# Expert tiles in two waves: the first dispatch inside the last batch's attention

## Chip, cores and metric

One NeuronCore of a Trainium2 chip runs the whole kernel. The time is the device time of one execution in microseconds (us). Engines: PE is TensorE, DVE VectorE, ACT ScalarE, POOL GpSimd, SP SyncE. All arithmetic is float32.

## What is computed

```python
# 8 batches of 512 tokens, width 256; "layernorm" without names has no gain or bias
x = x + cross_attention(layernorm(x), ctx)     # 16 heads, 64 keys, softmax kept on the top 32
# second block
h  = layernorm(x)
h1 = h + self_attention(layernorm(h; g1, b1)) @ wo + bo    # 16 heads of 16, 512 x 512 scores
hn2    = layernorm(h1; g2, b2)
logits = hn2 @ gate_w + gate_b                 # 4096 tokens x 8 experts
idx    = argmax(logits)                        # one expert for each token
y      = relu(hn2 @ w1[idx] + b1[idx]) @ w2[idx] + b2[idx]  # 256 -> 1024 -> 256
out    = x + h1 + y
```

## The kernel before

**Order.** Every engine's queue is written out by hand. Each piece of work is a Python generator that yields a planned time (`due(b, kind, n)` for batch b, from the tables `AT` and `PLACE`) and then issues its instructions; `weave` (L203) merges all generators of an engine by these times. The times are only places in an order: planned time 1240 is about 1057 us in the trace. Waits are semaphores that each piece writes itself, so a piece whose wait isn't met holds everything behind it on its engine.

**Attention.** For each batch the cross-attention (kinds such as sc, tk, av) runs a batch ahead of the self-attention. Of the latter, for each of four groups of four heads (g): first pass, 16 score tiles (`first_pass`, kind fs, into the PSUM banks `fr`, four of them used in turn); ACT's `upper_keys` and DVE's `maxima` (nx, L1247) take the maximum of each row and free the bank; `max_turn` (ct) turns the maxima, SP loads them into `qs`; second pass (`second_pass`, st), ACT's exponentials (`exps`, L1016), values (`heads_out`, L817). After group 3: `out_turn`, `out_proj`, then by block t of 128 tokens the residual `z_rows`, its mean and variance (`z_stats`, `z_moments`), POOL's `z_factors` (L1405 to L1407) and `residual_row` (L1416), ACT's `z_norm` into `row`, PE's `z_turn`, ACT's `z_turned`, PE's `gate` and DVE's `gate_logits` (L1296). SP stores `row` (normalised token beside its residual) into `rows_d` in HBM (`rows_store`, L601).

**Dispatch.** Behind all of that stands a second program block. DVE finds each token's expert (argmax), PE sums the one-hot matrix over tokens (L1591, L1592), DVE scans over the 32 token blocks and over experts, and gets the tile of each expert (39 tiles of 128 slots hold any routing), the list of weight rows and each token's slot. Four masks (`at_row`, L1552) and 32 list matmuls (L1633) turn slots into a list of tokens for each tile. Nearly every step waits for the one before it (`settle`). A tile whose expert is that of the tile two before gets an index out of bounds, so that its weights are not loaded again: tiles go in pairs from the two halves of the list of 40, each half in its own buffer.

**Tiles.** For tile n, q = n % 2: POOL gathers w1, rows and w2 (L1670), PE turns the rows (`turn`, L1599), ACT applies gain and bias (L1646), PE runs layer 1 into two banks (L1609), ACT and DVE make one half of the hidden layer each (L1654, L1573), PE runs layer 2 (L1620), DVE adds the residual (L1565), POOL scatters to `out` (L1688). Layer 1 has two pairs of banks, the turn two banks and layer 2 two banks. PE's order: layer 1 of n + 1, turn of n + 2, layer 2 of n.

```python
def weave(streams):
    waiting = [[next(s), s] for s in streams]
    while waiting:
        first = min(waiting, key=lambda w: w[0])
        place, first[0] = first[0], next(first[1], None)
```

Of the kernel before, what the change touches and what calls it, by code (L numbers as in the profile page):

```python
# [13 lines left out]
P = 128  # L14
# [12 lines left out]
SEGS = ETILES + ETILES % 2  # L27
# [195 lines left out]
RUNS = SEGS // 2  # L223
NROWS = 4


DCON = {}
for _name, _n in (("before", P), ("ones", P), ("order", E), ("steps", TILES), ("starts", SEGS + 1),
                  ("tile", ETILES), ("row", P), ("part", 1), ("token", TILES)):
    DCON[_name] = sum(n for _, n in DCON.values()), _n  # L230
NDCON = sum(n for _, n in DCON.values())


def reads(j, per, count):

    return j * per + count


def program(nc, x, ctxT, maskb, wqT, wk, wv, wo, cols, fwq, fwk, fwv, fwo, bo, gate_w, gate_b,
            w1b, w2b, ident_in, dcon_in, out):  # L240
    ctx = ExitStack()
    with ctx:
# [23 lines left out]
        bias_m = sb("bias_m", [P, B * CK], F32R)  # L266
        mask_u = sb("mask_u", [P, B * CK], U8)
        bo_b = sb("bo_b", [P, DM])
        gb_b = sb("gb_b", [P, E])
        wqT_s = sb("wqT_s", [P, HP, DM])  # L270
        wo_s = sb("wo_s", [P, HP, DM])
# [12 lines left out]


        kbd = sa("kbd", [P, HP, P])
        vbd = sa("vbd", [P, HP, P])
        M = sa("M", [P, KT, H * CK])
        VW = sa("VW", [P, HP, DM])
        xb = sa("xb", [P, NT, DM])  # L290
        xstat = sa("xstat", [P, NT, 6])
        xmv = sa("xmv", [P, NT, 2])
        xr = sa("xr", [P, NT, 2])
        xn = sa("xn", [P, 2, DM])
        xnT = sa("xnT", [P, KT, P])
        top = sa("top", [P, P], F32R)
        s = sa("s", [P, 2, H, CK])
        e = sa("e", [P, H, CK])
        m = sa("m", [P, H, CK])
        nb = sa("nb", [P, H, PAIRS])  # L300
        lo = sa("lo", [P, 2, H, PAIRS])
        nhi = sa("nhi", [P, H, PAIRS])
        mx = sa("mx", [P, 2, H])
        lo17 = sa("lo17", [P, H, 17])
        nh17 = sa("nh17", [P, H, 17])
        merged = sa("merged", [P, H, 17])
        thr = sa("thr", [P, H])
        sums = sa("sums", [P, 2, 2, H])
        den = sa("den", [P, H])
        rden = sa("rden", [P, 2, H])  # L310
        pT = sa("pT", [P, HP * P])
# [7 lines left out]
        yn = sa("yn", [P, DM])  # L319
# [28 lines left out]

        pre_ctx = pt[:, 0, 0:KT, :]
# [8 lines left out]
        xt = xs[2]  # L358
# [3 lines left out]
        ET, EH, EO = fr[0:2], [xs[0], xs[1], fr[2], fr[3]], [xt, ob]  # L362
# [88 lines left out]
        def _(sp):  # L451
# [156 lines left out]
            for q in rows_stored:  # L608
                sp.wait_ge(q, 16 * TILES // 2)
# [847 lines left out]
        def dc(name):  # L1457
            a, n = DCON[name]
            return dcon[:, a:a + n]
# [309 lines left out]
```

## Time and profile before

| | |
|---|---|
| median of 3 runs | 1388.57 us (1384.73 to 1390.09) |
| the profiled execution's own time | 1390.89 us |
| its span in the profile | 1389.1 us |
| PE, DVE, ACT, POOL busy | 92%, 67%, 62%, 46% |
| last gate logits start | 1057.41 us |
| layer 1 of tile 0 starts | 1096.92 us |
| last output add of the tiles | 1380.20 us |

Every view comes from one profiled execution; its times count from the start of the span. The chain of waits lists the work that ended last, followed back by what released each step. A table by stretches gives the busy time of each engine in a stretch, with the granted clock of TensorE (1.00 is 2.4 GHz, 0.50 is 1.2 GHz), the mean busy share of the 16 DMA engines, and GB/s. A timeline lists instructions in order, neighbours of one kind merged, with the idle time before them and its releaser in brackets.

### The profile page before, as it was taken

Reading aid. Unit: us, or ns where it says so; the run is one execution under the profiler, and the core shown is the slowest. Engines: PE = TensorE matmul, PEld = TensorE weight load, DVE = VectorE, ACT = ScalarE, POOL = GpSimd, SP = SyncE. Lnnn points to the kernel's source line nnn. Section 1 sums busy time; section 2 is a strip of 40 time slices with the busy share of each in tenths; the row PEclk is TensorE's granted clock in tenths of the full one; section 3 lists DMA queues with packets and bytes.
Section 4 is the critical chain, followed back from the end, with each engine's and each line's share of the span. In section 5 each row is a group of like instructions: output and inputs, shape, how many; then the busy total and the mean of one; then the engine's idle time right before and its main releaser. Section 6 shows DMA issues by size and latency. Waiting matters only on the chain. (4 is left out here: it accounts for less than half of the span.)

```text
span 1389.1 us, 26833 instructions
## 1 busy us (share of the span) xinstructions
PE 1284.7 (92%) x7138; PEld 924.2 (67%) x7138; DVE 935.5 (67%) x6106; ACT 854.5 (62%) x2061; POOL 641.8 (46%) x777
## 2 busy tenths in 40 slices
PE   7878899999999999999999999999983699999997
PEld 6445566577566666757756765665542699999996
DVE  3886997996998899699799879953434322222221
ACT  2433487787978869788787886976872122222221
POOL 2557444456346255535635535541002355555553
PEclk9998999999999999999999999999996699999999
DMA  5210641554175094356417416428511415331321
GB/s 190 83 62 9 168 91 34 137 119 90 68 163 99 26 187 93 73 114 148 91 63 161 93 39 167 94 62 185 106 39 60 160 54 179 127 109 54 118 81 52
DMA packets 103135, 140.55 MB, mean 101 GB/s; under 512 B 36482, under 2 KB 59656, under 8 KB 100936
## 3 DMA queue, kind: packets, MB, share of 16 engines
q1 hardware_dynamic: 86760, 106.51, 32.7%
q0 software_dynamic: 16224, 32.32, 7.1%
q8 instruction: 58, 0.95, 0.3%
q14 instruction: 93, 0.76, 0.2%
HBM read 161.81 MB, written 46.53 MB: 150 GB/s over the span
## 5 line engine op out<-in xcount | busy, mean ns | idle before, releaser
L1016 ACT ACTIVATE pt<-fr 128x512 f32<-128x512 f32 x512 | 277.1, 618 | 25.4 <-PE fr L616 22.3
L1247 DVE CUSTOM_DVE_ANT_0 over<-fr,over 128x256 f32<-128x256 f32 x512 | 198.0, 418 | 87.7 <-ACT over L1026 80.3
L1026 ACT ACTIVATE over<-fr 128x256 f32<-128x256 f32 x512 | 179.1, 391 | 54.8 <-PE fr L616 50.5
L616 PE MATMUL fr<-qs,ks 128*128 128x512 f32 x512 | 189.2, 452 | 3.7 <-DMA qs<-cT 1.3
L616 PE MATMUL fr<-ks,qs 128*128 128x256 f32 x512 | 171.2, 352 | 8.1 <-DVE nmax L1247 3.8
L1361 POOL TENSOR_TENSOR m<-m,e 128x1024 f32<-128x1024 f32 x32 | 75.8, 2369 | 187.9 <-DVE m L1183 187.9
L616 PEld LDWEIGHTS fr<-qs,ks 128*128 128x128 f32 x512 | 87.1, 188 | 86.7 <-issue 50.5
L616 PE MATMUL fr<-kd,qs 128*128 128x256 f32 x512 | 138.0, 284 | 0.0
L817 PE MATMUL ob<-pt,v 128*32 128x512 f32 x1024 | 136.4, 605 | 0.6 <-ACT pt L1016 0.5
L616 PEld LDWEIGHTS fr<-ks,qs 128*128 128x128 f32 x512 | 98.5, 192 | 43.8 <-DVE nmax L1247 25.0
L616 PE MATMUL xs<-M,xnT 128*128 128x512 f32 x256 | 122.7, 602 | 0.2 <-ACT xnT L875 0.2
L616 PE MATMUL xs<-VW,pT 128*128 128x256 f32 x512 | 119.5, 388 | 1.8 <-issue 1.7
L616 PEld LDWEIGHTS xs<-VW,pT 128*128 128x128 f32 x512 | 98.4, 195 | 16.0 <-issue 2.3
L616 PEld LDWEIGHTS fr<-kd,qs 128*128 128x128 f32 x512 | 99.2, 194 | 8.0 <-issue 4.8
L1160 DVE MAX8 lo<-lo 128x8 f32<-128x32 f32 x512 | 90.2, 176 | 0.0
L1353 POOL TENSOR_TENSOR e<-s,mx 128x1024 f32<-128x1024 f32 x32 | 60.9, 1903 | 63.4 <-issue 36.9
L1670 POOL DMA_INDIRECT w1s<-w1b,weight_list x39 | 40.5, 1039 | 106.6 <-DVE mid L1573 76.9
L1154 DVE MAX8 lo<-lo 128x8 f32<-128x32 f32 x512 | 89.7, 175 | 0.0
L1161 DVE MAX8 nh<-nhi 128x8 f32<-128x32 f32 x512 | 89.5, 175 | 0.0
L1155 DVE MAX8 nh<-nhi 128x8 f32<-128x32 f32 x512 | 89.3, 174 | 0.0
L1158 DVE MATCH_REPLACE8 nhi<-nh,nhi 128x32 f32<-128x32 f32 x512 | 89.0, 174 | 0.0
L1157 DVE MATCH_REPLACE8 lo<-lo 128x32 f32<-128x32 f32 x512 | 88.8, 173 | 0.0
(206 smaller groups left out, 2875.1 us busy)
## 6 DMA issues: line engine op xcount, KB each, us to landing
parts_d<-parts SPq DMA_DIRECT2D x32, 512.0 KB, 4.1
ks<-parts_d SPq DMA_DIRECT2D x128, 128.0 KB, 3.9
qs<-parts_d SPq DMA_DIRECT2D x128, 128.0 KB, 4.2
xy_d<-xy SPq DMA_DIRECT2D x32, 256.0 KB, 3.7
kd<-diff_d SPq DMA_DIRECT2D x128, 64.0 KB, 4.1
xyf<-xy_d SPq DMA_DIRECT2D x32, 256.0 KB, 4.0
rows_d<-row SPq DMA_DIRECT2D x32, 256.0 KB, 3.3
diff_d<-diff SPq DMA_DIRECT2D x16, 256.0 KB, 2.3
```

Source lines behind the costliest of these rows:

```text
L616: return pe.matmul(o, l, r, start=first, stop=last)
L817: ins = pe.matmul(ob[VC * h:VC * h + VC, :], v32[:, t, 4 * g + h, :], pt[:, t % 2, h, :], start=(t == 0), stop=(t == NT - 1))
L1016: act.activation(pt[:, t % 2, h, :], fr_bank(b, "st", 16 * g + n)[:, :], ACT.Exp, scale=D ** -0.5)\
L1026: act.activation(over[:, (16 * g + n + 64 * b) % NREL, :], fr_bank(b, "fs", 16 * g + n)[:, S // 2:S], ACT.Relu)\
L1154: v.max(lo17[:, h, 1:9], lv[:, h, :])
L1155: ins = v.max(nh17[:, h, 0:8], nv[:, h, :])
L1157: v.match_replace(lv[:, h, :], lo17[:, h, 1:9], lv[:, h, :], -BIG)
L1158: ins = v.match_replace(nv[:, h, :], nh17[:, h, 0:8], nv[:, h, :], -BIG)
L1160: v.max(lo17[:, h, 9:17], lv[:, h, :])
L1161: ins = v.max(nh17[:, h, 8:16], nv[:, h, :])
L1247: v.tensor_tensor_reduce(rest, fr_bank(b, "fs", 16 * g + n)[:, 0:S // 2], rest, 1.0, -BIG, ALU.add, ALU.max, nmax[:, g % 2, 4 * h + t:4 * ...
L1361: gp.tensor_tensor(m[:, :, :], m[:, :, :], e[:, :, :], ALU.mult).then_inc(em_ready, 1)
```

## The change

The expert tiles are split into two waves. Seven batches (3584 tokens) fill at least 21 whole tiles, whatever the routing; these are wave one, and only whole tiles are in it. What is left over of the seven batches and all of the last batch go into the 18 tiles of wave two. The total stays at 39. There is no second program block any more: everything is woven into the queues of the first.

- The first dispatch (28 token blocks) is cut into 30 pieces on DVE, placed from planned time 1117.5 on; its counts on PE at 1129; seven masks of 512 elements (`at_row` now has five buffers of four blocks) from 1160, 2.3 apart, and on PE four list matmuls for each, 9.5 later; the token list at 1184.5. POOL gathers the weights of tiles 0 and 1 at 1148, the first rows at 1186. The constants `dcon` are loaded in the last batch.
- Tiles have planned slots of 7.4 from 1243 on, behind the last gate matmul (1240.6). The turn of tile 0 stands at 1239.3, ACT's copy of it at 1239.8, between the last `z_norm` and the last `z_turned` (1241.0).
- The second dispatch (32 blocks) is woven into slots 5 to 12, its masks and list matmuls into slots 13 to 16.
- Layer 1 has one pair of banks (xs0, xs1), the turn one (xs2), layer 2 one (ob); lists use the rest. Semaphores count tiles instead of pairs. PE's order in a slot: layer 1 of n, turn of n + 1, layer 2 of n - 1.
- Buffers of the cross-attention share their SBUF with those of dispatch and tiles.
- For the last batch POOL's `z_factors` and `residual_row` get new places: rr0, rr1, zf0, zf1, rr2, zf2, rr3, zf3 (before: rr0, rr1, zf0 to zf3, rr2, rr3).

```diff
+EARLY = (B - 1) * NT
+FULL = -(-(EARLY * P - E * (P - 1)) // P)
+LATE = ETILES - FULL
+T0, SLOT_US = 1243.0, 7.4
+def slot_due(n, at=0.0):
+    return T0 + n * SLOT_US + at
+def free_places(first):
+    return (slot_due(n, at) for n in itertools.count(first) for at in (1.5, 2.1, 2.7, 3.3, 5.3, 5.9, 6.5, 7.1))
+COUNT_DUE = {0: 1129.0, FULL: slot_due(6, 4.1)}
+STEP_DUE = {0: (1117.5 + 1.1 * n + (8.0 if n > 4 else 0) for n in itertools.count()), FULL: itertools.chain(itertools.islice(free_places(5), 5), free_places(7))}
+LIST_DUE = {0: [1160.0 + 2.3 * n for n in range(EARLY // LIST)] + [1184.5],
+            FULL: [slot_due(13 + n // 3, (1.5, 3.2, 5.4)[n % 3]) for n in range(TILES // LIST)] + [slot_due(16, 1.5)]}
+FETCH_DUE, ROWS_DUE = (1148.0, 1148.6), 1186.0
...
-        ET, EH, EO = fr[0:2], [xs[0], xs[1], fr[2], fr[3]], [xt, ob]
+        EH, ET, EO = xs[0:2], xs[2], ob
+        LB = {0: (xs[0], xs[1], xs[2]), FULL: (fr[1], fr[2], fr[3])}
...
+            def layer1():
+                for n in range(ETILES):
+                    q = n % 2
+                    for half in range(2):
+                        yield slot_due(n, 1.85 * half)
+                        if half == 0:
+                            pe.wait_ge(turned_out, n + 1)
+                            pe.wait_ge(w1_in[q], 16 * (n // 2 + 1))
+                            wait(pe, mid_act, n)
+                            wait(pe, mid_dve, n)
...
+            def dispatch(k):
+                n_tiles, segs = (EARLY, FULL) if k == 0 else (TILES, LATE)
...
+                if k == 0:
+                    settle(v.tensor_copy(cnt[:, :], pre[:, a, n_tiles - 1, :]))
+                    mark, test = "fulls", ALU.is_ge
+                else:
+                    settle(v.scalar_tensor_tensor(cnt[:, :], taken[:, :], -float(P), pre[:, a, n_tiles - 1, :],
+                                                  ALU.mult, ALU.add))
+                    mark, test = "steps", ALU.is_gt
...
+            def list_rows():
+                for k, n_tiles in ((0, EARLY), (FULL, TILES)):
+                    first = 0 if k == 0 else EARLY // LIST
+                    for c in range(n_tiles // LIST):
+                        yield LIST_DUE[k][c]
+                        t0 = c * LIST
+                        if first + c > 4:
+                            dve.wait_ge(list_read, first + c - 4)
...
+            def fetch_w2():
+                for n in range(ETILES):
+                    yield FETCH_DUE[n] + 0.3 if n < 2 else slot_due(n - 1, 7.6)
+                    pool.wait_ge(weights_listed, 1 if n < FULL else 2)
+                    if n > 1:
+                        pool.wait_ge(l2_full, n - 1)
+                        pool.wait_ge(resb_ready, n - 1)
...
-                yield due(b, "zf", t)
+                yield due(b, "zf", t) if b < B - 1 else due(b, "za", t) + 0.9
...
-                yield due(b, "rr", t)
+                yield due(b, "rr", t) if b < B - 1 else due(b, "z_", t) + 1.3
```

## Rows read from the trace of the kernel before

**Rows 1.** Chain of waits, last part: start us, us, what
```profile
1062.97 1.22 PE xs L1591 x2
1064.19 0.87 PE ob L1592 x2
...
1083.12 7.03 PE ob L1633 x32
...
1096.92 4.69 PE xs L1609 x32
...
1362.44 3.57 PE fr L1609 x32
1366.23 3.46 PE xs L1620 x16
...
1380.20 0.44 DVE ot L1565
```

**Rows 2.** Timeline, end of the last batch: start, us, engine, line
```profile
1056.35 1.02 PE L616 MATMUL fr<-gw,znT 128*128 128x8 f32 x4 [0.90 <-ACT znT L876]
```

**Rows 3.** Stretches: us; PE, PEld, DVE, ACT, POOL busy; PEclk; DMA; GB/s
```profile
1000.00:1020.00 20.00, 18.43 (x105) 10.59 (x104) 10.94 (x55) 16.88 (x44) 0.00 (x0) 1.00 0.30 55
1040.00:1060.00 20.00, 10.43 (x52) 7.45 (x52) 5.21 (x18) 7.68 (x20) 6.98 (x16) 0.87 0.30 93
1057.40:1096.90 39.50, 10.44 (x41) 9.03 (x42) 22.81 (x54) 0.81 (x2) 9.70 (x7) 0.50 0.39 140
1140.00:1160.00 20.00, 20.00 (x137) 18.76 (x136) 5.27 (x17) 5.51 (x18) 10.78 (x11) 1.00 0.58 214
```

**Rows 4.** DVE in the last batch: timeline, then waits around L1247 from 999 to 1018
```profile
999.55 0.26 DVE L1258 RECIPROCAL rz<-fr 128x16 f32<-128x16 f32 x1 [12.59 <-PE fr L619]
...
1016.64 0.42 DVE L1247 CUSTOM_DVE_ANT_0 over<-fr,over 128x256 f32<-128x256 f32 x1 [0.33 <-ACT over L1026]
1022.70 0.42 DVE L1247 CUSTOM_DVE_ANT_0 over<-fr,over 128x256 f32<-128x256 f32 x1 [5.63 <-ACT over L1026]
...
  ACT over L1026: 6.0, 10
...
PE fr L616 <- DVE nmax L1247: 0.7, 3, 0.2
```

**Rows 5.** Groups by line, 1057.5 to 1097: busy us, mean ns
```profile
L1543 DVE TENSOR_TENSOR passed<-slot,dcon 128x1312 f32<-128x1312 f32 x1 | 1.5, 1526 | 0.0
L1492 DVE TENSOR_TENSOR oh<-logits,best 128x256 f32<-128x256 f32 x1 | 0.4, 426 | 0.0
```

**Rows 6.** Timeline of the tail: POOL, ACT; and stores to rows_d, time to landing
```profile
1053.57 1.40 POOL L1416 TENSOR_TENSOR row<-xyf,z 128x256 f32<-128x256 f32 x2
1054.11 0.59 ACT L876 ACTIVATE row<-z,zr 128x256 f32<-128x256 f32 x1
1055.49 0.81 ACT L876 ACTIVATE znT<-fr,col 128x128 f32<-128x128 f32 x2 [0.78 <-PE fr L619]
...
1049.32 6.00 SPq L601 DMA_DIRECT2D rows_d<-row  x4
...
DMA to landing us min/median/max: 2.0/2.0/2.3
```

**Rows 7.** Timeline of a tile: DVE's half of the hidden layer; layer 1 ended at 1105.19
```profile
1105.23 1.13 DVE L1573 TENSOR_SCALAR mid<-fr,w1s 128x128 f32<-128x128 f32 x4 [2.12 <-PE fr L1609]
```

**Rows 8.** Weight loads: a stretch with two, GB/s at the first loads, landing of w2s
```profile
1154.90:1162.10 7.20, 7.20 (x52) 6.79 (x52) 1.98 (x6) 1.91 (x7) 3.89 (x4) 1.00 0.77 285
...
GB/s 0 0 0 0 0 141 305 423 423 397 354 434 434 406 329 388 435 356 420 421 421 263 26 0 0 0 0 0 0 0 199 211 176 199 199 141 0 0 0 0
...
DMA to landing us min/median/max: 2.2/2.7/9.6
```

**Rows 9.** POOL's gathers of second-layer weights: once beside DVE's steps, once without
```profile
1075.14 2.33 POOL L1670 DMA_INDIRECT w2s<-w2b,weight_list  x1 [0.31 <-issue]
...
1153.44 1.00 POOL L1670 DMA_INDIRECT w2s<-w2b,weight_list  x1 [0.31 <-issue]
```

More of the change, by code:

```diff
@@ L1 @@
+import itertools
 from contextlib import ExitStack
@@ new lines, in program @@
+        best = se("best", [P, TILES])
+        tot = se("tot", [P, TILES, E])
+        pre = se("pre", [P, 2, TILES, E])
+        need = se("need", [P, E, TILES])
+        cnt = se("cnt", [P, E])
+        cum = se("cum", [P, 3, E])
+        base = se("base", [P, E])
+        limit = se("limit", [P, E])
+        taken = se("taken", [P, E])
+        slot = se("slot", [P, TILES])
+        passed = se("passed", [P, TILES, WIDE + 1])
+        at_tile = se("at_tile", [P, TILES, WIDE], F32R)
+        at_row = se("at_row", [P, 5, LIST, P], F32R)
@@ new lines, in rows_turn @@
+            def rows_turn():
+                for n in range(ETILES):
+                    yield slot_due(n - 1, 3.7)
+                    pe.wait_ge(rows_in[n % NROWS], 16 * (n // NROWS + 1))
+                    wait(pe, turned_out, n)
+                    for k in range(KT):
+                        ins = pe.transpose(ET[:, k * P:(k + 1) * P], rows[:, n % NROWS, k * P:(k + 1) * P], ident[:, :])
+                    ins.then_inc(turned, 1)
+            def layer1():
[8 more added lines that the diff above has]
+                            wait(pe, mid_dve, n)
+                        for f in range(FT // 2):
+                            ff = half * (FT // 2) + f
+                            for k in range(KT):
+                                ins = pe.matmul(EH[half][:, f * P:(f + 1) * P],
+                                                w1s[:, q, k * FF + ff * P:k * FF + (ff + 1) * P], znT2[:, q, k, :],
+                                                start=(k == 0), stop=(k == KT - 1))
+                        ins.then_inc(l1_full, 1)
@@ L1664, in _, with gather @@
-        @block.gpsimd
-        def _(pool):
-            gp = nc.gpsimd
-            def gather(dst, src, index, signal, bound=None):
+            def gather(dst, src, index, signal, bound):
                 pool.sem_inc(p_gate, 1)
@@ L1717, in _, with fetch_w1 @@
-            tiles(pool, tile)
-            scatter(ETILES - 1)
+            def fetch_w1():
+                for n in range(ETILES):
+                    yield FETCH_DUE[n] if n < 2 else slot_due(n - 2, 5.3)
+                    pool.wait_ge(weights_listed, 1 if n < FULL else 2)
+                    if n > 1:
+                        pool.wait_ge(l1_full, 2 * n - 2)
+                        pool.wait_ge(mid_act, n - 1)
+                        pool.wait_ge(mid_dve, n - 1)
+                    gather(w1s[:, n % 2, :], w1b, weight_list[:, n:n + 1], w1_in[n % 2], E * P - 1)
@@ new lines, in fetch_rows @@
+            def fetch_rows():
+                for n in range(ETILES):
+                    yield ROWS_DUE + 0.2 * n if n < NROWS - 1 else slot_due(n - NROWS + 1, 6.6)
+                    pool.wait_ge(tokens_listed, 2 if n < FULL else 4)
+                    if n == 0:
+                        pool.wait_ge(scratch_set, 16)
+                    for half in range(2):
+                        if n == 0:
+                            pool.wait_ge(rows_stored[half], 16 * EARLY // 2)
+                        if n == FULL:
+                            pool.wait_ge(rows_stored[half], 16 * TILES // 2)
+                    if n >= NROWS:
+                        pool.wait_ge(turned, n - NROWS + 1)
+                        pool.wait_ge(resb_ready, n - NROWS + 1)
+                    some, last = (rows_d[0:EARLY * P, :], EARLY * P - 1) if n < FULL else (rows_d, TOK)
+                    gather(rows[:, n % NROWS, :], some, token_list[:, n:n + 1], rows_in[n % NROWS], last)
```

619 lines of the change are left out of this document (325 added, 294 removed).

## Prediction

> **What bounds the kernel now.** I read the chain of waits first. From 1096.92 us to 1380.20 us it is PE and nothing else: layer 1 of a tile (32 matmuls, 3.57 us), layer 2 of the one before (16 matmuls, 3.46 us), and between them the 0.22 us in which the next tile's rows are turned: 7.25 us a tile, 39 tiles [rows 1]. Ahead of it is a serial piece: the last gate matmul ends at 1057.37, then come the load of the constants, some fifty small DVE steps, PE's 32 list matmuls, a gather of rows, and layer 1 of tile 0 at 1096.92 [rows 1, 2]. In that stretch PE is busy 10.44 us of 39.50, at half clock [rows 3]. The table by stretches shows the rest: in the last batch's attention PE is still full (18.43 of 20 us from 1000), DVE half empty; in the tiles DVE has 5.3 of 20 us [rows 3].
>
> **Term 1, the gap, -39.6 us.** The last gate matmul ends at 1057.37 (1056.35 + 1.02) [rows 2]. If all that tile 0 needs is there, its layer 1 can start then instead of at 1096.92: 39.55 us. It needs lists for seven batches, weights, and rows. By place in the planned order the first dispatch stands in the last batch's second and third head groups (1000 to 1026 in the trace), the weight gathers behind it, the row gathers behind the last first-pass step of the batch. The row gathers go out at about 1037 (rival E) and are wanted at 1069, so they are hidden.
>
> **Term 2, DVE in the last batch, +8.8 us.** This decides. The first dispatch is 30 pieces. Pieces 0 to 4 stand ahead of PE's counts, 5 to 8 ahead of the reciprocal that ran at 999.55; DVE was idle 12.59 us before that one, so they are free [rows 4]. Pieces 9 to 29 and the first two of seven list masks are woven between the row maxima of heads 32 to 57, which ran between 1000.2 and 1017.0. Their cost: 256 elements take 0.43 us, 1312 take 1.53 [rows 5], so a step costs about 0.16 us + 1.04 ns an element, and 0.04 us lie between steps that wait for each other. Three scan steps 1.4; need, totals, the three-step scan over experts, tile compare and weight list (0.66, 0.67, 0.78, 0.66, 0.9) 3.7; the six small steps of base, taken and limit 1.2; seven steps over 224 elements 3.05; two over 28x23 1.74; two small 0.58; two over 28x22 1.68; two masks of 512 elements 1.45. Sum 14.8 us. DVE's idle time in that stretch is 6.0 us, in ten waits for ACT [rows 4]. So 8.8 us do not fit. Do they reach PE? A row maximum is what frees its PSUM bank, the banks are four and taken in turn, and PE, DVE and ACT each hold a fixed order: behind a late maximum stand PE's next head, then its second-pass matmuls, then ACT's exponentials. PE already waits for nmax in this stretch [rows 4]. Nothing later has slack to give it back (ACT 16.88 and PE 18.43 of 20 us [rows 3]). I take 8.8. Bounds: 0, if PE's lead of four banks and uneven waits swallow it, and 14.8, if none of the idle time is used.
>
> **Term 3, PE in the last batch, +2.5 us.** 28 list matmuls and the counts. The 32 of before took 7.03 us at half clock, 0.22 each [rows 1, 3]; at full clock 0.11, as layer 1's 3.57/32 [rows 1]: 3.1 us. The counts took 1.22 + 0.87 at half clock [rows 1], at 224 of 256 columns and full clock 0.9. PE is 92% busy, but in second passes ACT sets the pace. Bounds 0 and 4.0; I take 2.5, nearer the full end because PE is nearly full.
>
> **Term 4, the tail of the last batch, +2.5 us.** On POOL row 2 of the residual now stands ahead of the factors of normalisation 2, and it waits until the store of row block 0 has landed: issued 1049.32, 2.0 us to land, so 1051.4 [rows 6]. Then 0.7 for the row and 1.25 for the three steps of the factors: 1053.4. Residual row 3 and factors 3 follow in the same way, done 1055.4; ACT normalises at 1055.4 against 1054.11, +1.3. Then the turn of tile 0 and ACT's copy of it stand between the last transpose and the copy that the gate needs: PE 0.4, ACT 0.81 [rows 6], +1.2. Sum 2.5. Bounds 1 and 4.
>
> **Term 5, filling the pipeline, +1.2 us.** With one pair of layer-1 banks instead of two, layer 1 of tile 1 waits for both halves of tile 0's hidden layer. DVE starts 0.04 us behind layer 1's end and takes 1.13 [rows 7]. In later tiles this lies beside the turn and layer 2 (3.68 us), with 2.5 us to spare; the one output bank is read within 0.5 us of layer 2's end [rows 1] and wanted 3.8 us after it. So steady tiles stay at 7.25. Without that cover it would be 1.2 us a tile, 46 in all. At most 3.0 us of dispatch steps stand ahead of the hidden layer (slot 8), begun 1.1 us into the slot: 0.4 us late, still covered.
>
> **Term 6, the second dispatch, +4.6 us.** DVE's some 50 steps lie beside PE: in the fullest slot (pieces 13 to 20) 5.1 us beside 1.9 of tile work (5.27 of 20 us [rows 3]). PE's part is on the path: counts 1.05 and 32 x 0.11 = 3.5. Bounds 3.5 and 6. Stores, constants and waits on SP: the constants go out 6 us ahead of need, one issue of about 0.4 us ahead of a store; nothing.
>
> Sum: -39.55 + 8.8 + 2.5 + 2.5 + 1.2 + 4.6 = -19.95 us. The profiled execution took 1390.89 us (span 1389.1); it would take 1370.9. Against the median, 1388.57, that is **1368.6**. What bounds it then is DVE in the last batch, and PE in the tiles.
>
> **What is near the limit and costs nothing here: weights.** Running the reference's routing on its inputs gives 436, 407, 1260, 225, 440, 457, 727 and 144 tokens by expert. From these the old order loads new weights at 8 of 39 tiles, the new one at 17 (0, 1, 3, 4, 5, 8, 11, 15, then 21, 22, 24, 25, 29, 30, 33, 35, 37), since the second wave starts the experts again. Where the old kernel loads at two tiles in a row the DMA moves 285 GB/s, and PE stays full [rows 8]. Three in a row is 2.1 MB + 0.4 MB each 7.25 us, 345 GB/s: the first two tiles' loads showed slices of over 400 [rows 8]. Landing took up to 9.6 us [rows 8]; second-layer weights go out about 0.5 us into a tile's slot and layer 2 needs them 3.8 us into the next, 10.6 us later: it fits barely.
>
> A gather on POOL whose descriptors are written while DVE runs a long step took 2.33 us, with DVE quiet 1.00 for the same amount of weights [rows 9]. Four gathers a slot, 0.3 us apart, need 5.2 of 7.25 us; at 2.3 each 10.4, so POOL would fall 3.1 us a slot behind. The Trainium skill's page "SBUF — State Buffer", section "Who interferes with whom", says that a VectorE copy in its two-port mode shuts GpSimd out while it writes descriptors, and that a tensor_tensor does not. By that rule only the short copies and scalar steps here would hold POOL, and no slot grows; the trace has a long tensor_tensor step (L1543, 1.53 us [rows 5]) beside the slow gather, which speaks against the second half of it, unless the second of two full loads simply waited for room.
>
> **Rivals.** (A) *The attention swallows term 2*: PE's four banks of lead and the uneven waits hide the steps. For: DVE idles 12.59 and 5.63 us close by [rows 4]. Against: the order is fixed and those holes lie outside. Time 1368.6 - 8.8 = 1359.8, and 1357.3 with term 3 hidden too. (B) *The stall costs the clock*: with term 2 PE is busy about 16 of 25 us from 1000. In the tail, at 10.43 of 20 us, the mean clock is 0.87 [rows 3]. If it falls at 1010 for some 15 us, half of the PE work there doubles: +7, 1376. Against: PE's share is higher here than in the tail, where most of the stretch still ran at full clock. (C) *POOL falls behind in the second dispatch*: 3.1 us in each of slots 7 to 9 and 13 to 15, less about 7 of slack in each run: +5, 1374. (D) *Slower than before: weight loads bound the tiles.* The nine added loads would each have to hold layer 2 up by 19.95/9 = 2.2 us; from there on the change loses. The place is tiles 3 to 5, 22 and 25. At 4 us each it is 1368.6 + 36 = 1405. Against: PE never waits in the tiles of before, and 285 GB/s is below what the same queue reached. (E) *It does not start on time*: tile 0's rows or lists are late, because the last list mask stands behind maximum 59. Lists at about 1037, rows at 1045, need at 1069: 24 us of slack. Each us late would cost one.
>
> **Chances.** Forecast 0.56 (its own range 1363 to 1375), A 0.18, B 0.11, C 0.07, D 0.04, E and other mishaps 0.04. The range takes A at its low end and B and C with the high bounds of terms 3 and 4: 1357 to 1380. About 0.5% (6.9 us) is what a measurement of this kernel can tell from no change. Faster by more: all but D, E and the ends, 0.93; within it 0.04; slower 0.03.
>
> **What would show it.** The chain after should still be PE in the tiles, with no wait for w1s or w2s; tile 0's layer 1 right behind the gate matmul, near 1071 (terms 1 to 4: 1096.9 - 39.55 + 13.8 = 1071.2). DVE from 1000 to 1025 should be full, and PE's waits there should name nmax; if they do not, term 2 is wrong and A holds. The second-dispatch slots should be longer than 7.25 us by their PE work alone. A half clock at 1010 to 1025 shows B; POOL gathers of 2 us and late w1s in the tiles show C; PE waiting for w2s at tiles 4 and 5 shows D.

## The result, and the profile after

The changed kernel takes 1381.04 us (median, 1373.81 to 1389.35), the kernel before 1392.78 us with more runs than the three of the forecast (1384.73 to 1396.37). The ratio is 0.9925, 95% interval 0.9901 to 0.9948: faster by 0.75%, some 10.4 us, where 20 were forecast, and the time lies 1 us above the upper end of the range. The profiled execution took 1383.86 us (span 1382.1).

I cut both traces at the same events: the four copies cT of the last batch (M1 to M4: each sends a head group's row maxima off to be loaded into qs for its second pass), the end of the last gate matmul (G), the start of tile 0's layer 1 (L1), the last output add. Later experiments gave more traces: e9 and e10 are the kernel before, e1 the changed one. All in us; "mean" takes every later trace in which that stretch is unedited.

| stretch | before: profile, e9, e10 | changed: profile, e1 | mean difference | forecast |
|---|---|---|---|---|
| seven batches: first cT of batch 0 to M1 | 801.3, 798.7, 799.7 | 807.0, 804.7 | +6.6 (11 traces) | 0 |
| M1 to M2 | 7.83, 7.83, 7.84 | 8.23, 8.23 | +0.4 | 0 |
| M2 to M4 | 39.33, 39.31, 39.30 | 51.69, 51.84 | +12.4 (7 traces; an eighth is e13) | +11.3 (terms 2, 3) |
| M4 to G | 30.22, 33.99, 33.44 | 36.29, 33.08 | +2.9 (8 traces) | +2.5 (term 4) |
| G to L1 | 39.35, 39.03, 39.10 | -0.14, -0.15 | -39.3 | -39.55 (term 1) |
| L1 to the last add | 283.48, 284.52, 284.11 | 290.86, 291.56 | +7.2 (10 traces) | +5.8 (terms 5, 6) |

The differences sum to -9.8 us, close to the 10.4 that the runs show. Every term of the forecast is there, the largest miss among them 1.5 us; what is missing is the first row, a stretch in which the forecast saw no change at all.

The changed kernel by stretches, from its table (columns as in [rows 3]), which answers to the first of [rows 3]:

```profile
1015.00:1020.00 5.00, 3.57 (x23) 1.74 (x20) 4.58 (x24) 2.09 (x6) 2.03 (x2) 1.00 0.93 150
1020.00:1025.00 5.00, 3.99 (x15) 2.61 (x14) 4.79 (x19) 2.13 (x7) 2.35 (x3) 0.64 0.92 360
1025.00:1030.00 5.00, 2.81 (x10) 2.27 (x11) 4.79 (x16) 1.41 (x4) 0.00 (x0) 0.50 0.98 406
1030.00:1035.00 5.00, 4.63 (x25) 3.56 (x24) 4.53 (x17) 4.06 (x10) 0.00 (x0) 0.84 0.28 116
```

DVE is full for 20 us, PE has holes, and then PE's granted clock falls to its lower level (0.50, 1.2 GHz). Its list of PE's waits from 985 to 1053 names DVE. First the kernel before, from its M1 to its M4 (979 to 1027), where all waits for DVE are 1.9 us, then the changed kernel, where these three are 7.4:

```profile
PE fr L619 <- DVE nmax L1247: 1.2, 4, 0.4
PE fr L616 <- DVE nmax L1247: 0.7, 3, 0.2
```

```profile
PE fr L687 <- DVE nmax L1411: 3.3, 10, 0.7
PE fr L687 <- DVE on L1430: 2.5, 2, 2.0
PE fr L690 <- DVE nmax L1411: 1.6, 3, 1.0
```

Its timeline of PE at the end of the last batch, answering to [rows 2]:

```profile
1079.52 0.63 PE L966 MATMUL xs<-ident,rows 128*128 128x128 f32 x2
1081.75 1.02 PE L687 MATMUL fr<-gw,znT 128*128 128x8 f32 x4 [1.59 <-ACT znT L1017]
1082.63 5.53 PE L982 MATMUL xs<-znT,w1s 128*128 128x128 f32 x32
1087.99 0.38 PE L966 MATMUL xs<-ident,rows 128*128 128x128 f32 x2
1089.46 3.81 PE L982 MATMUL xs<-znT,w1s 128*128 128x128 f32 x32 [1.09 <-DVE mid L1636]
```

Layer 1 of tile 0 starts right behind the last gate matmul: the change does what it says. Layer 1 of tile 1 waits 1.09 us for DVE's half of tile 0's hidden layer (term 5), and the first layer 1 still runs partly at the low clock (5.53 us for what takes 3.7 later).

### The profile page after: what moved, and what is told of

Read it like the earlier page. It is cut to its first block, busy times and chain, and to the rows that moved or that the text cites. A ratio compares the mean times of both kernels' runs of the same rounds, so it can differ in the third digit from the quotient of the medians.

```text
span 1382.1 us, 27238 instructions
## 1 busy us (share of the span) xinstructions
PE 1295.5 (94%) x7170; PEld 934.0 (68%) x7170; DVE 951.3 (69%) x6175; ACT 855.7 (62%) x2061; POOL 641.5 (46%) x777
## 3 DMA queue, kind: packets, MB, share of 16 engines
q1 hardware_dynamic: 86760, 106.52, 35.1%
## 4 chain that ended last, share of the span: by engine, by line
PE 69%; DVE 8%; issue 5%; ACT 3%; POOL 2%; DMA 2%; SPq 0%; POOLq 0%; ACTq 0%; DVEq 0%
PE fr L687 21%; PE xs L687 16%; PE xs L982 10%; PE ob L1000 10%; PE ob L888 7%; PE xs L690 3%; DVE over L1411 2%; PE fr L690 2%; DMA xyf<-xy_d 2%; ACT pt L1157 1%; ACT over L1167 1%; PE xs L966 1%; DVE nh L1325 1%; DVE lo L1324 1%; POOL m L1721 1%
## 5 line engine op out<-in xcount | busy, mean ns | idle before, releaser
L687 PE MATMUL fr<-ks,qs 128*128 128x256 f32 x512 | 175.3, 359 | 11.7 <-DVE nmax L1411 5.4
L1226 ACT ACTIVATE mid<-xs,w1s 128x128 f32<-128x128 f32 x156 | 44.5, 368 | 174.1 <-PE xs L982 174.1
L982 PEld LDWEIGHTS xs<-znT,w1s 128*128 128x128 f32 x1248 | 146.9, 194 | 3.1 <-ACT znT L1214 1.3
L982 PE MATMUL xs<-znT,w1s 128*128 128x128 f32 x1248 | 147.7, 277 | 1.1 <-DVE mid L1636 1.1
L1000 PE MATMUL ob<-w2s,mid 128*128 128x256 f32 x624 | 142.1, 380 | 0.6 <-DVE ot L1657 0.6
L687 PE MATMUL fr<-kd,qs 128*128 128x256 f32 x512 | 141.3, 289 | 0.0
L1000 PEld LDWEIGHTS ob<-w2s,mid 128*128 128x128 f32 x624 | 115.3, 190 | 14.9 <-issue 1.0
L1636 DVE TENSOR_SCALAR mid<-xs,w1s 128x128 f32<-128x128 f32 x156 | 43.9, 344 | 86.3 <-PE xs L982 83.2
L1324 DVE MAX8 lo<-lo 128x8 f32<-128x32 f32 x512 | 90.5, 177 | 0.0
```

Of the source, the lines that this page charges most:

```text
L687: return pe.matmul(o, l, r, start=first, stop=last)
L982: ins = pe.matmul(EH[half][:, f * P:(f + 1) * P], w1s[:, q, k * FF + ff * P:k * FF + (ff + 1) * P], znT2[:, q, k, :], start=(k == 0), stop ...
L1000: ins = pe.matmul(EO[:, 0:DM], mid[:, q, f, :], w2s[:, q, f, :], start=(f == 0), stop=(f == FT - 1))
L1226: ins = act.activation(mid[:, q, f, :], EH[0][:, f * P:(f + 1) * P], ACT.Relu, bias=w1s[:, q, KT * FF + f:KT * FF + f + 1])
L1324: v.max(lo17[:, h, 9:17], lv[:, h, :])
L1636: ins = v.tensor_scalar(mid[:, q, f, :], EH[1][:, c0:c0 + P], w1s[:, q, KT * FF + f:KT * FF + f + 1], 0.0, ALU.add, ALU.max)
```

## The experiments

Kernels e2 to e8, e11 to e14 and e16 to e18 are edits of the changed kernel; no edit changes the output. In diffs, line ends that don't matter are "...".

**e1, the changed kernel again**

> The changed kernel once more, unedited, for a second trace of it. Milestones: the second load of the turned maxima (M2, 995.6 us in the first trace), the fourth (M4, 1046.8), the end of the last gate matmul (G, 1082.8), the last output add (1373.5). If the terms are properties of the order, M2 to M4 is 51.2 us again (39.4 before), M4 to G 36.0 (29.9 before), G to the last add 290.7, each within 1 us. What differs between the two traces ahead of the last batch (4.3 us between the first trace and that of before) is scatter of executions, if it comes out otherwise here; a rival is that the new place of the buffers in SBUF slows every batch, then it is 4 us again.

Median 1382.69, ratio 0.9922 (0.9893 to 0.9952). M2 to M4 51.84, M4 to G 33.08 (3.2 less than in the first profile), L1 to the end 291.56. The stretches in DVE's hands and in the tiles repeat within 0.7 us; the tail depends on whether the clock is up (mean granted clock from M4 to G 0.92 here, 0.72 in the profile).

**e2, DVE's pieces 9 to 29 and masks in its idle stretches; list matmuls behind the attention's last values**

```
-STEP_DUE = {0: (1117.5 + 1.1 * n + (8.0 if n > 4 else 0) for n in itertools.count()), ...
+STEP_DUE = {0: (1117.5 + 1.1 * n if n < 5 else 1125.5 + 1.1 * n if n < 9 else 1163.5 + 0.5 * (n - 9) if n < 18
+                 else 1185.0 + (n - 18) if n < 21 else 1192.0 + 0.5 * (n - 21) for n in itertools.count()), ...
-LIST_DUE = {0: [1160.0 + 2.3 * n for n in range(EARLY // LIST)] + [1184.5],
+LIST_DUE = {0: [1197.5, 1198.0, 1198.5, 1199.0, 1199.5, 1205.6, 1206.2, 1210.0],
...
-FETCH_DUE, ROWS_DUE = (1148.0, 1148.6), 1186.0
+FETCH_DUE, ROWS_DUE = (1148.0, 1148.6), (1212.0, 1228.5, 1228.7)
+PE_LIST_DUE = (1205.3, 1205.35, 1205.4, 1208.4, 1208.5, 1209.2, 1209.3)
```

> Same work, other places: pieces 9 to 29 of the first dispatch and its masks stand in DVE's idle stretches (behind the maxima of head tile 57, behind the last maximum, behind the third normalisation), the 28 list matmuls behind the last values, the first rows' gather just ahead of the last residual rows. DVE theory: M2 to M4 falls from 51.2 to about 41 (39.4 before, plus the argmax's 1 and something for the counts), total 9 us less than the changed kernel. Rival, that the stretch is long because of the clock or of PE's list matmuls alone: it falls by 3 at most. M4 to G may grow by up to 3 us for the list matmuls in the tail, or shrink, if they keep the clock up.

Median 1376.16, ratio 0.9892 (0.9849 to 0.9934). M2 to M4 is 41.04: 10.7 of the 12.4 us are back. But M4 to the first output row z of the batch is 22.49 us, 16.84 in e1. Its waits of PE from 1025 to 1053, its chain, and its timeline of POOL say why:

```profile
PE fr L689 <- DMA qs<-cT: 5.6, 1, 5.6
```

```profile
1030.01 6.04 DMA qs<-cT
```

```profile
1025.74 1.28 POOL L1783 DMA_INDIRECT w1s<-w1b,weight_list  x1 [47.64 <-issue]
...
1029.92 1.02 POOL L1783 DMA_INDIRECT w2s<-w2b,weight_list  x1 [0.30 <-issue]
```

The later steps put the weight gathers (4 MB) right ahead of the fourth load of qs from cT: it lands after 6.04 us, and PE stands still for 5.6. A wait for DVE had been turned into a wait for a transfer.

**e3, eight more DVE steps of 256 elements between pieces**

```
+                if k == 0:
+                    for _ in range(2):
+                        settle(v.tensor_tensor(need[:, :, :], need[:, :, :], need[:, :, :], ALU.add))
```

(at four places, one shown)

> Eight added steps over 256 elements (0.46 us each with their wait, 3.7 us in all, on a buffer that is no longer used) between pieces 17 and 21 of the first dispatch. DVE theory: M2 to M4 grows by 3.7 us, from 51.2 to 54.9. Rival, that PE's bank lead or the clock sets that stretch: under 1 us.

M2 to M4 is 55.33, 3.6 us more than 51.7 for 3.7 us of steps. Each us of DVE in that stretch is a us of the kernel; no lead of PE swallows it (rival A).

**e4, POOL's residual rows 2 and 3 behind the factors, as before**

```
-                yield due(b, "rr", t) if b < B - 1 else due(b, "z_", t) + 1.3
+                yield due(b, "rr", t) if b < B - 1 else due(b, "z_", t) + 1.3 if t < 2 else due(b, "za", 3) + 0.91 + 0.1 * t
```

> POOL's residual rows 2 and 3 of the last batch go back behind the factors of all four blocks, as in the kernel before; nothing else. Order theory: the third and fourth normalisation no longer wait for a store to land, M4 to G falls from 36.0 by 1.3 to 2 us (at half clock). Rival, that the whole excess of the tail (6 us) is the clock: nothing.

From the last z to its normalisation 3.13 us, against 4.82 and 4.63 in the profile and e1: 1.6 us. M4 to G as a whole is 34.54, between their 36.29 and 33.08, so the 1.6 is seen only where the stretch is cut finely. Over all traces the same piece takes 4.3 to 5.0 us in the eleven with the new order; of the nine with the old order seven take 2.9 to 3.3, but e12 and e15 take 4.3. So the order is not the only thing that can lengthen it.

**e5, each first-wave list matmul twice**

```
+                            if k == 0:
+                                pe.matmul(LB[k][1][:, 0:cols], at_row[:, (first + c) % 5, t - c * LIST, :],
+                                          at_tile[:, t, 0:cols])
```

> Each of the 28 first-wave list matmuls is issued twice (the first of the two into a bank that nobody reads), 28 added matmuls of 0.13 us, 3.7 us of TensorE work, between the third cT copy and the last gate matmul. If TensorE's added work counts in full, as term 3 of the prediction took it, the time from the second cT copy (M2) to the first output row z of the last batch, 68.7 us in the repeat of the changed kernel, grows by 3.5 or more. If VectorE leads that stretch and TensorE has slack in it, it grows by less than 1 us.

M2 to M4 57.98 (+6.3), M4 to the first z 19.72; M2 to the first z 77.7 against 68.7 and 70.0. TensorE's added work counts for more than its own 3.1 to 3.7 us, and in this trace the clock falls a second time while the list matmuls run; how much of the 6.3 is the clock's is not separated. Its table by stretches:

```profile
1030.00:1035.00 5.00, 5.00 (x21) 3.78 (x24) 0.55 (x1) 1.98 (x4) 0.00 (x0) 0.50 0.00 0
1035.00:1040.00 5.00, 5.00 (x32) 2.38 (x25) 0.00 (x0) 2.29 (x6) 0.00 (x0) 0.85 0.00 0
```

So once the list matmuls run it is PE, not DVE, that is short: here DVE has 0.55 of 5 us and PE none free. Terms 2 and 3 are both real, one behind the other.

**e6, dummy matmuls through the tail**

```
+            def keep_busy():
+                for at in (1208.45, 1209.15, 1212.3, 1215.5, 1220.0, 1223.4, 1224.6, 1227.15, 1229.5, 1230.6, 1231.5,
+                           1239.4, 1240.5):
+                    yield at
+                    for _ in range(5):
+                        pe.matmul(xs[1][:, 0:P], ident[:, :], ident[:, :])
```

> 13 x 5 dummy 128x128 matmuls on TensorE, put into its idle places from the last attention head to tile 1, into a bank that nobody reads. If the fallen clock is what the end of the last batch and the first layer 1 cost, the granted clock stays at 0.95 or more from the fourth cT copy (M4) to tile 1, M4 to the last gate matmul falls from 33.1 to 36.3 (the two profiles of the changed kernel) to 32.5 or less, and tile 0's first layer 1 from 6.2 to 6.7 us up to the next one's to 5.5 or less. If waits between the engines set it, both stay, or grow by up to 2 us for the dummies.

Half and half. Layer 1 of tile 0 runs at full clock, and L1 to the last add is 289.15, 2.1 us less than the mean; the wait for DVE stays:

```profile
1078.25 3.82 PE L982 MATMUL xs<-znT,w1s 128*128 128x128 f32 x32
1083.38 3.81 PE L982 MATMUL xs<-znT,w1s 128*128 128x128 f32 x32 [1.09 <-DVE mid L1643]
```

M4 to G is 34.97, no better than without, though the mean granted clock is 0.95 there: PE is now busy 33.0 us of it, against 21.6 in e1, so the dummies fill the waits between engines and leave the stretch as long as it was.

**e7, all of it together: e2's places, e4's order, an earlier turn of tile 0's rows, and the first weight gathers held**

```
+                    if n == 0:
+                        pool.wait_ge(c_loaded, 16 * G * B)
...
-                    yield slot_due(n - 1, 3.7)
+                    yield slot_due(n - 1, 3.7) if n else due(B - 1, "zT", 2) + 0.2
```

> The moved VectorE steps of e2, the old order of GpSimd's last two multiplies of e4, the turn of tile 0's rows ahead of the last turn, and the first weight gathers held until the fourth context load (qs from cT) has landed. If the weight gathers are what made that load take 6.04 us and TensorE wait 5.6 us in e2, the time from the fourth cT copy to the first z falls from 22.5 back to 17 us and the whole is 1368 us (e2 1376.2 - 5.6 - 1.5 for GpSimd's order - 1.2 for the turn). If something else held the load, it stays at 22 us and the whole at 1373.

Median 1366.93, ratio 0.9806 (0.9775 to 0.9837). M4 to the first z is 17.84: held behind the load, the gathers cost nothing. Last z to its normalisation 2.93, from there to G 3.06 (4.39 in e1): the turn's 1.3 us.

**e8, every tile loads its weights**

```
-                settle(v.scalar_tensor_tensor(wix[:, some], keep[:, some], float(E), ex[:, some], ALU.mult, ALU.add))
+                settle(v.scalar_tensor_tensor(wix[:, some], keep[:, some], 0.0, ex[:, some], ALU.mult, ALU.add))
```

> Every one of the 39 tiles gathers its weights, 39 loads instead of 17: 2.1 MB of weights and 0.4 MB of rows and output in each slot of 7.5 us, 335 GB/s. If the queue has that much left, as the 395 GB/s seen during the first weight gathers says, the time from the first layer 1 to the last output add stays at 291.5 within 2 us. If weight loads bound the tiles (rival D, at 285 GB/s 8.8 us a slot), it grows by 1.3 us for each of the 22 added loads, 29 us, and TensorE is seen waiting for the weights.

L1 to the last add 294.3, 3.1 us over the mean, for 22 more loads: 0.14 us each, where rival D needed 2.2. PE waits for w2s once, for 0.2 us. Its 40 slices of the span show all queues together at 335 to 364 GB/s through the tiles:

```profile
GB/s 191 83 61 10 168 88 37 133 127 87 69 161 99 27 184 93 77 108 154 81 72 163 93 39 137 120 67 133 139 172 69 161 356 352 335 350 360 348 364 184
```

**e9 and e10, the kernel before, unedited**

> The kernel before, unedited, profiled once more. In nine profiles of the changed kernel and its variants the first cT copy of the last batch (M1) fell between 978.7 and 988.8 us, mean 983.7; the one profile of before has it at 979.99. If the batches ahead of the change just scatter, before scatters as well (980 to 988). If the change costs some 4 us ahead of M1, before stays at 980 within 1 us.

> The same again: M1 between 980 and 988 by scatter, 980 within 1 us if the change costs time there. M1 to the last output add stays at 400.2 within 1.5 us by both.

M1 is at 976.79 and 973.13, below even the 979.99 of the first trace. Part of M1's scatter has nothing to do with this: the first cT copy of batch 0 comes at 173.5 to 180.1 us in either kernel. From there to M1 the kernel before takes 798.7 to 801.3 us, the eleven traces of the changed kernel with its buffers in their new places 803.7 to 810.2. The ranges don't touch. So 6.6 us are lost in code that the change was thought to leave alone. (M1 to the last add was 404.7 and 403.8, not within 1.5 of 400.2: the tail scatters in this kernel too.)

**e11, dummy matmuls in DVE's stretch**

```
+                for n in range(14):
+                    yield 1152.0 + n
+                    for _ in range(4):
+                        pe.matmul(xs[1][:, 0:P], ident[:, :], ident[:, :])
```

> 14 x 4 dummy 128x128 matmuls on TensorE at the planned places where VectorE's added steps leave it idle in the last batch (about 1010 to 1022 us), into a bank that nobody reads there. The time from the second to the fourth cT copy is 51.7 in all profiles of the changed kernel. If the fallen clock behind VectorE's steps costs (rival B), the granted clock stays at 0.9 or more from 1015 to 1030 and M2 to M4 falls by 2 to 4 us. If VectorE alone sets the pace, it stays at 51.7 or grows by up to 3 us for the dummies.

The granted clock stays at its upper level, and it does not help:

```profile
1015.00:1020.00 5.00, 5.00 (x47) 4.99 (x47) 4.72 (x17) 1.25 (x4) 1.25 (x2) 1.00 0.97 346
1020.00:1025.00 5.00, 5.00 (x47) 5.00 (x46) 3.41 (x11) 1.35 (x4) 0.00 (x0) 1.00 1.00 416
```

M2 to M4 is 56.49, 4.8 us longer. PE is busy 52.4 us of it, against 44.6 of 51.7 in the profile: the dummies take more than the clock would give back.

**e12, e7 with e6's dummies**

> e7 (moved VectorE steps, GpSimd's old order, early turn, held weight gathers) with the dummy matmuls of e6 through the end of the last batch. If e6's gain in the first layer 1 (2.4 us from the first layer 1 to the last output add) adds to e7, the profile shows first layer 1 to last output add at 289.2 against 291.6 and the whole is 1364 to 1365 us against 1366.9. If the dummies hold up TensorE's own work by as much, it is at 1367 again.

Median 1371.67, ratio 0.9848 (0.9826 to 0.9869): slower than e7. L1 to the last add is 289.15 as foreseen, but M4 to G is 37.03 against 31.06: 2.4 us won, 6 lost in these two traces, with PE busy 35.5 us of that stretch instead of 23.5. Not all of the 6 need be the dummies': in e7's trace the clock was up without them (0.97), and e18 below, with e7's order, takes 34.55 us at 0.80.

**What SyncE's queue says.** With that, the 6.6 us ahead of the last batch were open. In every trace of the changed kernel the same transfers take longer. First e10 (before), then the changed kernel, from the page's list of queues (packets, MB, share of 16 engines' time) and of issues (KB each, us to landing):

```profile
q1 hardware_dynamic: 86760, 106.51, 32.7%
...
parts_d<-parts SPq DMA_DIRECT2D x32, 512.0 KB, 3.9
ks<-parts_d SPq DMA_DIRECT2D x128, 128.0 KB, 3.9
...
kd<-diff_d SPq DMA_DIRECT2D x128, 64.0 KB, 4.1
```

```profile
q1 hardware_dynamic: 86760, 106.52, 35.1%
...
parts_d<-parts SPq DMA_DIRECT2D x32, 512.0 KB, 4.3
ks<-parts_d SPq DMA_DIRECT2D x128, 128.0 KB, 4.2
...
kd<-diff_d SPq DMA_DIRECT2D x128, 64.0 KB, 4.7
```

The same packets, the same bytes within 0.01 MB, 7% more time. The change regroups the SBUF buffers (those of cross attention now come last, so that the dispatch's can lie over them). By the addresses in the two compiled programs, hnT, parts, qs, ks, kd and diff start at multiples of 512 bytes in the kernel before, and 32 bytes behind one in the changed kernel.

**e13, the changed kernel with its buffers moved back**

```
+        shift = sa("shift", [P, 120])
         hnT = sa("hnT", [P, KT, S])
```

> The changed kernel with 480 unused bytes a partition ahead of hnT, so that parts, qs, ks, kd and diff start at multiples of 512 bytes as in the kernel before. If their place costs the time ahead of the last batch, the seven batches (first cT copy of batch 0 to that of batch 7) take 799 to 801 us as before, against 804 to 810 in all traces of the changed kernel, SyncE's queue is back at 32.7% of the DMA engines, the kd loads land in 4.1 us, and the median falls from 1382 to about 1375. If the order of work costs it, nothing moves.

**e14, 64 bytes behind a multiple of 512** (the same with `[P, 8]`)

> The changed kernel with 32 unused bytes there: the buffers at multiples of 64 bytes, 64 behind a multiple of 512. If 64 bytes are what matters, as in e13: 799 to 801 us for the seven batches and kd landing in 4.1 us. If 512 are, as in the changed kernel: 804 to 810 and 4.7.

**e15, the kernel before with its buffers moved out of place** (the same line, `[P, 8]`, in the kernel before)

> The kernel before with 32 unused bytes ahead of hnT: parts, qs, ks, kd and diff 32 bytes behind a multiple of 512, as in the changed kernel, and nothing else. If the place costs the time, it is slower than before by 5 to 7 us (ratio 1.004 to 1.005), with 804 to 810 us for the seven batches and kd landing in 4.7 us. If the order of work does, it is equal to before.

**e17, a multiple of 256, none of 512** (`[P, 56]` in the changed kernel)

> The changed kernel with 224 unused bytes ahead of hnT: parts, qs, ks, kd and diff at a multiple of 256 bytes that is none of 512. If 256 is the boundary, SyncE's queue takes 33.5% of the DMA engines' time and kd lands in 4.1 us, as in e13. If 512 is, 34.5% or more and 4.4 us or more, as in e14.

| kernel | parts, qs, ks, kd, diff start at | seven batches, us | q1 share | kd lands in, us | median, us (ratio) |
|---|---|---|---|---|---|
| before (3 traces) | 512 n | 798.7 to 801.3 | 32.7 to 33.1% | 4.1 | |
| e15, before moved | 512 n + 32 | 807.1 | 35.2% | 5.0 | 1399.18 (1.0037, 1.0013 to 1.0061) |
| changed (profile, e1) | 512 n + 32 | 807.0, 804.7 | 35.1, 35.2% | 4.7 | 1382.69 (0.9922) |
| e14 | 512 n + 64 | 802.9 | 34.5% | 4.4 | 1378.38, one run |
| e17 | 512 n + 256 | 801.4 | 33.1% | 3.9 | 1375.79, one run |
| e13 | 512 n | 801.9 | 33.5% | 4.1 | 1375.62 (0.9860, 0.9821 to 0.9899) |

Both sides agree: the place alone costs the kernel before 0.37%, 5.2 us, and its return gives the changed kernel 5 to 7 us of median (1381.04 and 1382.69 against 1375.62, four executions). By one trace each, a multiple of 256 is as good as one of 512, and one of 64 is between. The added bytes move every buffer behind them, xyf and row among them, so these runs don't tell which of the buffers counts how much. The Trainium skill's page "DMA: Bandwidth & Descriptors", section "How a descriptor splits into AXI transactions", says that a descriptor is cut into transactions of up to 256 bytes that must start at multiples of 256, and that bytes ahead of its start are fetched unused. By that rule a descriptor of whole 256-byte pieces that starts elsewhere takes one transaction more. The trace agrees in where the boundary lies (33.1 and 33.5% against 35.1%); by the count of transactions 64 bytes off should cost as much as 32, and the runs show 34.5 against 35.1%.

How a longer landing becomes time shows at the end of batch 6. From SyncE's timeline in e10, the kernel before, the issue of two row stores:

```profile
962.33 3.16 SPq L601 DMA_DIRECT2D rows_d<-row  x2
```

The same line in e1, and under it, from the view of the tile z, what its engine sat idle for:

```profile
964.19 6.16 SPq L670 DMA_DIRECT2D rows_d<-row  x2
```

```profile
  DMA xyf<-xy_d: 3.0, 1
```

The issue takes twice as long, the last load of xyf is late, DVE's z waits 3.0 us for it, and PE 2.9 for z. Over all seven batches PE's waits for z are 0 to 1.2 us in the three traces of before, 3.8 to 6.6 us in the twelve with the buffers 32 bytes off (e15 among them), and 0 to 2.1 us in e13, e16, e17 and e18. The mean granted clock of the seven batches goes the same way: 0.994 to 0.999, 0.985 to 0.997, and 0.993 to 0.995; what each of the two is worth is not separated. The page of the changed kernel has this load in the chain that ended last, over the whole span:

```profile
PE fr L687 21%; PE xs L687 16%; PE xs L982 10%; PE ob L1000 10%; PE ob L888 7%; PE xs L690 3%; DVE over L1411 2%; PE fr L690 2%; DMA xyf<-xy_d 2%; ACT pt L1157 1%; ACT over L1167 1%; PE xs L966 1%; DVE nh L1325 1%; DVE lo L1324 1%; POOL m L
```

e13's own profile has a second lesson. M2 to M4 is 57.65 us there, 51.7 to 52.0 in the seven others. Its DVE steps and PE's idle time are the same, but the low clock, which lasts 7 to 10 us in the others, lasted some 24. From its table by stretches:

```profile
1015.00:1020.00 5.00, 2.94 (x10) 2.39 (x11) 4.79 (x17) 1.41 (x5) 0.00 (x0) 0.50 0.99 411
1020.00:1025.00 5.00, 4.85 (x20) 4.08 (x18) 4.23 (x16) 3.83 (x9) 0.00 (x0) 0.50 0.22 88
1025.00:1030.00 5.00, 5.00 (x19) 2.49 (x19) 0.69 (x2) 2.17 (x4) 0.00 (x0) 0.50 0.00 0
1030.00:1035.00 5.00, 5.00 (x17) 2.49 (x18) 0.00 (x0) 2.07 (x4) 0.00 (x0) 0.50 0.00 0
```

PE works without a break from 1025 on and the clock is still down. This is rival B at nearly its price (+6 us against 7), in one trace of eight; it may be part of why single executions of the changed kernel lie up to 15 us apart. Beside DVE's stall the low clock costs little: from M2 to M4 the mean granted clock is 0.93 in e4 and e17 and 0.90 in the profile, e1, e6, e8 and e14, for 51.7 us in the two and 51.7 to 52.0 in the five. The stretch in the profile, e17 and e13:

```profile
994.79:1046.48 51.69, 44.60 (x246) 24.93 (x244) 30.98 (x126) 35.94 (x81) 4.39 (x4) 0.90 0.56 135
987.26:1038.92 51.66, 43.38 (x246) 24.05 (x244) 30.98 (x126) 35.86 (x81) 4.39 (x4) 0.93 0.52 136
984.66:1042.31 57.65, 50.45 (x246) 28.57 (x244) 30.98 (x126) 36.07 (x81) 4.39 (x4) 0.79 0.47 120
```

**e16, e7 with the buffers at multiples of 512**

> e7 with the 480 bytes of e13. If the place costs 6.6 us, 1366.9 - 6.6 = 1360 us (ratio 0.976), else 1367 (0.981).

Median 1362.60 (1356.80 to 1366.93), ratio 0.9768 (0.9742 to 0.9795). Seven batches 800.5, M2 to M4 41.48, M4 to G 31.00. The forecast of 1360 holds but for 2.6 us: against e7's 1366.93 the place gives 4.3 us here, not 6.6, and the intervals of the two ratios overlap.

**e18, e16 with xy, xyf, row, kbd, vbd and xb at multiples of 512 too**

```
+        shift0 = sa("shift0", [P, 48])
         xy = sa("xy", [P, 2, 2 * DM])
...
+        shift2 = sa("shift2", [P, 40])
         xyf = sa("xyf", [P, 2, 2 * DM])
```

> e16 with xy, xyf, row, kbd, vbd and xb at multiples of 512 bytes too (640 unused bytes a partition in all). If their place costs as well, SyncE's queue falls from 33.5% to 32.7% or less of the DMA engines' time, xyf lands sooner than in e16, and the whole is 1 to 3 us under e16's 1362.6 (ratio 0.975). If the rest comes from elsewhere, the share and the time stay.

The queue's share falls to 32.6%, xyf lands in 3.9 us instead of 4.1 and kbd in 3.9 instead of 4.4, but the median is 1361.78, ratio 0.9763 (0.9743 to 0.9782): not to be told from e16. The likely reason is that those transfers were hidden already; no run tests it.

## Why the prediction was wrong

The step that failed is one that the prediction does not have. It took everything ahead of the last batch for unchanged and put no term on it, although the diff moves nearly every buffer in SBUF; it weighed what the change does to the order of work and never asked what it does to addresses. The seven batches took 6.6 us more. The place of parts, qs, ks, kd and diff in SBUF makes most of it: by the traces, moving them out of place costs the kernel before 7.2 us there (e15), and moving them back gives the changed one 4.8 (e13, e16, e17, e18); by the medians it is some 4 to 7 (e15 5.2, e13 5.4 to 7.1, e16 against e7 4.3). Without the 6.6 us the forecast of the gain would have been missed by 3.5 us instead of 10, and 1375.6 (e13) would have lain in the range. The 1.8 us that e13, e16, e17 and e18 leave on average lie in the step from batch 6 to batch 7 (98.5 to 100.6 us against 97.9 to 98.7). PE's wait for z in that step is 2.1, 0, 1.9 and 0.9 us in these four and 1.2, 0 and 0 in the three of before, so the late load of xyf is at least part of it; why it is still late there is open.

- **Term 1**, -39.55: -39.3. Layer 1 follows the gate matmul; lists and rows were there in time (no rival E).
- **Terms 2 and 3**, +11.3: +12.4, and 0.4 more from M1 to M2. The mechanism held: DVE's steps count in full (e3: 3.6 us for 3.7), row maxima free the banks, nothing gives it back, so rival A is out. Two details were off. PE's part is not softened by ACT's pace: e5 charges it with more than its own length. And the clock does fall with the stall (rival B), in every trace of the changed order; beside DVE's own stall that cost nothing that can be seen (e4 and e17 against the others), but in e13, where it outlasted the stall, it was 6 us more. With the steps in DVE's idle stretches only 1.7 us of 12.4 remain (e2).
- **Term 4**, +2.5: +2.9 over eight traces, and e4 and e7 find its parts: POOL's order some 1.6 us (forecast 1.3; e12 and e15 show that the order alone does not explain every long one), the turn 1.3 by e7 and 0.9 against the kernel before (1.2). The single profile said +6.1, the repeat +2.9; the kernel before scatters by 3.8 us in this stretch, with its clock (30.2 us at a mean granted clock of 0.96, 33.4 and 34.0 at 0.77 and 0.74). A reader of one trace would have blamed the tail wrongly.
- **Terms 5 and 6**, +5.8: +7.2. The wait of 1.09 us is as forecast (1.2). Of the 1.4 us too much, 0.6 is a wait that term 5 put at nothing. The prediction held the one output bank covered by the 3.8 us between two layers 2; at the last tile nothing stands between them, and PE waits for DVE to read the bank (the changed kernel's timeline of PE):

```profile
1365.54 3.62 PE L1000 MATMUL ob<-w2s,mid 128*128 128x256 f32 x16
1369.76 3.69 PE L1000 MATMUL ob<-w2s,mid 128*128 128x256 f32 x16 [0.61 <-DVE ot L1657]
```

  The clock explains less than it seems. Tile 0's layer 1 runs partly at the low level behind the tail, 5.4 to 6.3 us, and e6 gains 2.1 us by holding it up; but in the kernel before it took 4.9 to 5.9 us too, so the difference between the kernels is some 0.4 us.
- **Rival D** is far off: with all 39 tiles loading, the tiles lengthen by 3.1 us in all (e8).
- **The base.** The three runs shown of before had a median of 1388.57; with more runs it is 1392.78. So the absolute forecast started 4 us low, and the range of 23 us held no share for that, nor for executions 15 us apart.
- **Rival C** did not come. POOL's weight gathers take 1.00 to 1.39 us in the slots of the second dispatch, and PE waits for none. From e1's timeline, a gather of the first dispatch beside a short step of DVE with both operands in SBUF, and one of the second beside two list masks:

```profile
1014.13 0.99 POOL L1781 DMA_INDIRECT w2s<-w2b,weight_list  x1 [0.30 <-issue]
1014.11 0.44 DVE L1576 TENSOR_TENSOR ow<-tot,oh 128x224 f32<-128x224 f32 x1
...
1176.27 1.39 POOL L1781 DMA_INDIRECT w2s<-w2b,weight_list  x1 [0.91 <-DVE ot L1657]
1176.10 1.29 DVE L1616 TENSOR_TENSOR at_row<-best,dcon 128x512 fp32r<-128x512 f32 x2
```

In the kernel before, around the gather of [rows 9] that took 2.33 us from 1075.14:

```profile
1075.08 1.53 DVE L1543 TENSOR_TENSOR passed<-slot,dcon 128x1312 f32<-128x1312 f32 x1
1076.64 1.52 DVE L1545 TENSOR_REDUCE best<-passed 128x32 f32<-128x1312 f32 x1
...
1077.78 0.99 POOL L1670 DMA_INDIRECT w1s<-w1b,weight_list  x1 [0.30 <-issue]
```

By the rule of the Trainium skill's page "SBUF — State Buffer", section "Who interferes with whom", which the forecast weighed, a tensor_tensor does not shut GpSimd out while it writes descriptors. The rows agree for short steps (0.99 us beside 0.44) and not for longer ones: 1.39 us beside masks of 0.69 each and 2.33 beside 1.53, while a gather beside the end of a reduction of 1.52 took 0.99. So the doubt that the forecast raised stands. The gathers grew by less than the steps beside them took, and the steps of the second dispatch are short, which fits that rival C had no price here. No run varies this alone.

## What to carry to other kernels

When a diff moves buffers, compute where each one that a DMA writes or reads starts before and after, and keep those with long or frequent transfers at multiples of 256 bytes: 480 unused bytes a partition were worth 4 to 7 us here, a fair part of what the new order of work had won. Compare the untouched stretches of both traces first; a difference there is the cheapest clue, and it needs two or three traces of each kernel, since single executions differ by more than most terms. Work that is put onto an engine in a tightly coupled stretch counted in full here even though that engine was half idle, unless it went into the engine's own long waits; and what it triggers (here a 4 MB gather) must be kept off the next load that someone waits for.

## What the runs showed of the hardware that was not expected

- A buffer's start in SBUF changes what a transfer costs: 86760 packets of one queue took 32.6 to 33.5% of the engines' time with the buffers at multiples of 256 or 512 bytes, 34.5% at 64 bytes behind, 35.0 to 35.6% at 32 behind (all traces), and the kd loads landed in 3.8 to 4.1, 4.4 and 4.6 to 5.3 us.
- With 39 weight loads in a row the tiles moved 335 to 364 GB/s in all, and it cost 3.1 us in 290 (e8).
- A load of qs from cT that PE waits 1.3 us for took 6.04 us with a 4 MB gather ahead of it.
- The granted clock stayed at its lower level for some 24 us in one trace, 10 of them with PE busy without a break (e13). Dummy matmuls that kept it up cost more than it gave in DVE's stretch (e11: +4.8 us) and, by medians whose intervals overlap a little, in the tail (e12: +4.7 us against e7); in the first layer 1 they gave 2.1 us (e6).
- POOL's gathers took 0.99 us beside tensor_tensor steps of DVE of 0.44 us, 1.39 beside steps of 0.69 and 2.33 beside one of 1.53 (both operands in SBUF).
